# Streaming 1,792 spare columns per step through TensorE in an LSTM's two pauses

### What does this kernel compute?

```python
def step(carry, xp):               # xp: one row of x @ W_ih.T + b_ih + b_hh
    h, c = carry                   # 256 values each
    gates = xp + h @ W_hh.T        # 1,024 values
    i, f, g, o = jnp.split(gates, 4, axis=-1)
    c = jax.nn.sigmoid(f) * c + jax.nn.sigmoid(i) * jnp.tanh(g)
    h = jax.nn.sigmoid(o) * jnp.tanh(c)
    return ((h, c), h)
```

### Which lines change?

`stream(n)` is a matmul of the first n columns of the high weights against one of their blocks, written to PSUM bank 7, which nothing reads in this stage. Each step issues two of them (512 and 256 columns) between the identity matmuls and the wait for h, and two (512 each) behind the last products. Nothing waits for their results; they stand in TensorE's program order.

```diff
+                    def stream(n):
+                        m(pb[7][:, 0:n], w_hi[:, 0, 0, :], w_hi[:, :, :, :].rearrange("p k g m -> p (k g m)")[:, 0:n],
+                          start=True, stop=True, skip_group_check=True)
+
                     def step(b, u, r):
                         t = b * P + u
                         e.wait_ge(summed[3], t + 1)
                         for n in range(4):
                             m(bG[n][:, 0:KD * SUMS].rearrange("p (h c) -> p c h", c=SUMS)[:, 2:SUMS, :], ident_b[:, :],
                               xp[r][:, :, u, n * KD:(n + 1) * KD], start=True, stop=False, skip_group_check=True)
+                        stream(512)
+                        stream(256)
                         e.wait_ge(h_first, t + 1)
                         for n in range(3):
                             low(n)
```

### What does the profiler show before the change?

How to read it: one execution, slowest core, us unless ns; L and a number is a source line. 1 busy time by engine, 2 the same in 40 slices (tenths; PEclk the granted TensorE clock), 3 DMA queues, 4 the chain that set the end, 5 groups by cost and what they waited for, 6 DMA issues and landing times. The chain is left out here.

```text
span 20949.9 us, 649726 instructions
## 1 busy us (share of the span) xinstructions
PE 13774.8 (66%) x241581; PEld 10304.3 (49%) x241582; DVE 11011.0 (53%) x66810; ACT 7125.2 (34%) x36969; POOL 3542.6 (17%) x4947
## 2 busy tenths in 40 slices
PE   0201777775777777777777777777777763556999
PEld 0100334554666666666666666666666652333344
DVE  7201666665555555555555555555555565443222
ACT  0001772112444444444444444444444431001111
POOL 1555665551000000000000000000000002660000
PEclk9999997665555555555555555555555556667999
DMA  0000002221000000000000000000000001230000
GB/s 21 12 1 4 1 1 54 70 71 22 3 3 3 3 3 3 3 3 3 3 3 3 3 3 3 3 3 3 3 3 3 3 3 41 89 89 20 4 3 4
DMA packets 177015, 303.61 MB, mean 14 GB/s; under 512 B 87956, under 2 KB 118000, under 8 KB 173682
## 3 DMA queue, kind: packets, MB, share of 16 engines
q0 software_dynamic: 131664, 225.03, 4.1%
q1 hardware_dynamic: 42530, 40.21, 0.6%
HBM read 242.27 MB, written 22.75 MB: 13 GB/s over the span
## 5 line engine op out<-in xcount | busy, mean ns | idle before, releaser
L874 PE MATMUL bank<-h_parts,w_lo 128*128 128x1 f16 x100000 | 4539.1, 167 | 1674.1 <-DVE h_parts L990 1674.1
L978 DVE TENSOR_REDUCE gate_in<-bank 128x2 f32<-128x10 f32 x25000 | 3374.2, 166 | 2728.1 <-PE bank L880 2728.1
L874 PEld LDWEIGHTS bank<-h_parts,w_lo 128*128 128x128 f16 x100000 | 3647.7, 105 | 2225.5 <-DVE h_parts L990 2194.7
L880 PE MATMUL bank<-h_parts,w_hi 128*128 128x2 f16 x100000 | 4204.4, 166 | 0.0
L880 PEld LDWEIGHTS bank<-h_parts,w_hi 128*128 128x128 f16 x100000 | 3633.9, 104 | 0.0
L806 ACT ACTIVATE sig_f<-gate_in 128x2 f32<-128x2 f32 x6250 | 1272.8, 204 | 6103.4 <-DVE gate_in L978 6103.4
L888 PE MATMUL bank<-xp,ident_b 128*128 128x6 bf16 x25000 | 1733.4, 179 | 1656.5 <-DVE gate_in L978 1456.3
L888 PEld LDWEIGHTS bank<-xp,ident_b 128*128 128x128 bf16 x25000 | 1238.6, 109 | 2340.4 <-DVE gate_in L978 2125.4
L854 POOL COPY B<-h_rows 128x256 f32 (+1 forms) x49 | 19.4, 396 | 12095.6 <-DVE h_rows L991 12095.6
L990 DVE TENSOR_TENSOR h_parts<-sig_o,tan_c 128x2 f16<-128x2 f32 x6250 | 1026.1, 164 | 1680.9 <-ACT tan_c L814 1680.9
L516 PE MATMUL bank<-diag,ones 128*128 128x512 f32 x1664 | 910.3, 630 | 1418.0 <-ACT diag L502 1418.0
(11 more groups left out here) (271 smaller groups left out, 17071.8 us busy)
## 6 DMA issues: line engine op xcount, KB each, us to landing
ar_e<-ar_table,ar_idx POOLq DMA_INDIRECT x832, 2.2
rows<-gat_table,gat_idx POOLq DMA_INDIRECT x832
fe<-feat_table,f_idx POOLq DMA_INDIRECT x832, 2.7
sorted_edges<-stage POOLq DMA_INDIRECT x782, 2.1
gat_table<-hrow SPq DMA_DIRECT2D x49, 130.0 KB
feat_table<-B SPq DMA_DIRECT2D x1, 6272.0 KB, 19.7
X<-in_x SPq DMA_DIRECT2D x1, 6144.0 KB
out<-X SPq DMA_DIRECT2D x12, 512.0 KB
```

The lines of the kernel that those rows point to most:

```text
L874: m(bG[n][:, h * SUMS:h * SUMS + 1], w_lo[:, k, n * KD + h, :], h_parts[:, k, 0:1], start=False, stop=False, skip_group_check=True)
L880: ins = m(bG[n][:, h * SUMS:h * SUMS + 2], w_hi[:, k, n * KD + h, :], h_parts[:, k, :], start=False, stop=k == KD - 1, skip_group_check=True)
L978: v.tensor_reduce(gate_in[:, n, :], bG[n][:, 0:KD * SUMS].rearrange("p (h c) -> p h c", c=SUMS), AX.X, ALU.add).then_inc(summed[n], 1)
```

### What were the times without the change?

| what | value |
|---|---|
| median of 3 runs | 20,972.71 us (20,954.05 to 20,975.46) |
| profiled execution, its own time | 20,952.03 us |
| profiled execution, span | 20,949.9 us |
| mean granted TensorE clock | 0.637 |
| 1,000 us inside the LSTM (10,000 to 11,000): PE busy | 727.55 us |
| the same: DVE busy, ACT busy | 592.50 us, 451.54 us |
| the same: granted TensorE clock | 0.50 |
| the same: executions of the step | 513 |

### Faster or slower?

The kernel now needs 14.5% more time.

| | before | with the change |
|---|---|---|
| median, lowest to highest, us | 20,969.53 (20,954.05 to 20,975.46) | 23,978.76 (23,884.54 to 24,144.97) |
| ratio, 95% interval | | 1.1445 [1.1376, 1.1514] |
| profiled execution, span, us | 20,949.9 | 23,922.4 |
| LSTM, first to last gate sum (VectorE), us | 5,033.9 to 17,217.8 | 5,046.5 to 20,188.7 |
| the same per step (6,250 steps), us | 1.949 | 2.423 |

By the medians the kernel is 3,009 us slower. The two profiled executions are 2,972.5 us apart; of these the LSTM alone makes 15,142.2 - 12,183.9 = 2,958 us, and the rest of the kernel stayed nearly as it was.

What follows compares the result with a forecast made beforehand. The LSTM step was taken as a closed loop through TensorE, VectorE and ScalarE, 1.93 us, with all hanging on the granted clock. A gain of 6,250 x 0.12 = 750 us gave 20,220 us, range 19,650 to 24,950 us.

Steps and rivals of the forecast that it cites:

- That TensorE without a pause would be granted 2.4 GHz: LSTM stage: with the streams TensorE would never pause at 1.2 GHz, so a clock rise was held the likelier case.
- The case that the prediction held to be less likely: LSTM: one- or two-column products need not count as clock work; clock stays 1.2 GHz, 24,850 us; slower by over 0.2%: 0.41.
- That the clock comes out on one side or the other: LSTM clock makes two separate cases: 20,220 us at 2.4 GHz or 24,850 us at 1.2 GHz.
- The step at 1.2 GHz: LSTM at 1.2 GHz without pause: 32 products at 0.028 us, four identity matmuls, 1.49 us streams, about 2.55 us a step.
- The gain at 2.4 GHz: LSTM step: high products start 0.07 us earlier, first gate's products and drain lose 0.03 to 0.14 us; 0.12 us taken.
- That the streams roughly fit into both pauses at 2.4 GHz: LSTM pauses at 2.4 GHz: 1,024 columns (0.43 us) behind the last product, 768 (0.32 us) behind identity matmuls, both roughly fit.

### Why was the prediction wrong?

**The main cause.** The change made the kernel 14.45% slower (23,979 against 20,970 us) because the LSTM ran most of its time at a granted TensorE clock of 0.50, 1.2 GHz, where the 1,792 streamed columns do not fit into TensorE's pauses. A step without work on the next block's input projection took 2.45 us there instead of 1.93, and the first recurrent products (`low`, which need the first half of h) started 0.55 us after that half was ready instead of 0.06. At 1.00 the same step took 1.89 us. The mean granted clock of the stage was 0.60, so that about four fifths of the time went by at the slow level; over all kinds of step, the mean was 2.58 us at 0.50 and 1.93 us at 1.00, against 1.95 us before. What shows that it was this and not the streams as such: one more stream of 512 columns, 2,304 in all, brought the clock to 0.98 and the kernel to 21,367 us, 2,612 us faster than the change, with more work; and 1,024 columns, in whichever of the two ways they were placed, which fit at 1.2 GHz, left a step without projection work at exactly 1.93 us.

**That TensorE without a pause would be granted 2.4 GHz: this step failed.** The prediction read from the gather stage, where the clock stood at 1.00 after a stretch with TensorE busy 3.38 of 3.41 us, that the clock would rise for a TensorE without a pause. It had no pause, and the clock was at 0.50 in stretches with TensorE busy 10.00 of 10.00 us. The row that the step rested on was of another kind of work:

```profile
18592.97 3.78 PE L1267 MATMUL bank<-fe,hot 128*128 128x256 f32 x8 [2.04 <-DMA fe<-feat_table,f_idx]
```

Each of these matmuls streamed 256 columns; in the LSTM, 32 of some 40 matmuls a step stream one or two. Whether that difference is what kept the clock down was not tested by itself. The case that the prediction held to be less likely named it (products of one or two columns need not count as work for the clock) and gave slower a chance of 0.41. The page before spoke for it too: TensorE was busy for 728 of 1,000 us of the LSTM, and the clock stood at 0.50. By the Trainium skill ("TensorE: Matmul & The Clock Gate", What's actually happening) the slow clock is the default and activity releases it. The traces agree in the direction: the mean clock of the stage was 0.50 with 1,024 added columns a step, 0.60 with 1,792 and 0.98 with 2,304.

**That the clock comes out on one side or the other: wrong too.** The prediction weighed two pure cases, 20,220 and 24,850 us. The clock switched to and fro within the stage, and a fifth of the time at 1.93 us a step with four fifths at 2.58 us makes 1 / (0.2 / 1.93 + 0.8 / 2.58) = 2.42 us, between the two cases. That is why the time is inside the range, on the side that was held to be less likely.

**The step at 1.2 GHz: mechanism right, size off by 0.10 us.** For the case that the clock stays low, the prediction added up 2.55 us for a step that TensorE fills without a pause; 2.45 was measured in a step without projection work. The mean at this level was 2.58 us, since the steps with projection work overflow further; these were not in the sum. So it was luck that 2.55 us is close to the mean: one error was nearly made up for by the other. How much the steps with projection work matter was seen with 512 columns in each pause: 606 us over the kernel before, 585 of them in these steps, and 177 us after the stream behind the products had been left out in them (they are 41 of 128).

**The gain at 2.4 GHz: mis-sized, 0.04 us instead of 0.12.** The prediction let the high products (they need both halves of h) start 0.07 us earlier, right behind the second half of h, and let the first gate's products and their drain, the time to their result, lose 0.03 to 0.14 us. Measured at 1.00, the high products started 0.32 us behind the low ones instead of 0.34, since the twelve low ones ahead of them hardly got faster, and the first gate's sum started 0.27 us behind them instead of 0.28. The weight loads of these twelve, before at 0.50, and then with the change at 1.00:

```profile
10000.65 0.40 PEld L874 LDWEIGHTS bank<-h_parts,w_lo 128*128 128x128 f16 x12 [0.39 <-DVE h_parts L990]
```

```profile
8510.53 0.37 PEld L874 LDWEIGHTS bank<-h_parts,w_lo 128*128 128x128 f16 x12 [0.35 <-DVE h_parts L998]
```

They took 0.40 us at 0.50 and 0.37 us at 1.00; less the last one's 0.105 and 0.096 us, that is 26.8 and 24.9 ns from one to the next. The Trainium skill ("TensorE: Matmul & The Clock Gate", Wait — 56ns, not 53.3ns?) says that the spacing of matmuls never falls below about 25 ns however few columns they have; the trace agrees with its 24.9 ns. So even at full clock and with no overflow about 6,250 x 0.04 = 250 us, 1.2%, was all that there was to win, an estimate from these steps, against a loss of 0.52 us in each step without projection work at the slow clock. Neither of the runs near full clock got below the kernel before: 21,367 us with 2,304 columns throughout, and 21,343 us with 1,792 of them kept in the steps with projection work, where the clock was 0.94.

**That the streams roughly fit into both pauses at 2.4 GHz: right.** There the low products started 0.06 us after h, as before. Of the steps with projection work, the one with a gate's bias row took longer at 1.00 too, 2.18 us.

**What stays open:** why the clock changes where it does. In the trace of the change it rose 153 times within the stage, each time in a step with projection work, and fell 153 times, 106 of them in the step right behind a gate's bias row. With 2,304 columns 34 of its 57 falls lay in that step too, and 21 in the last step of a block. Nothing in the projection's own matmuls was varied, so what in them moves the clock isn't shown, and no run kept the clock at 1.00 for the whole stage.

### What carries over to other kernels?

Before buying a higher clock with filler work, measure what the critical instructions gain from it at both levels; products of one or two columns, each with a weight load of its own, came 26.8 ns apart at the slow level and 24.9 at the fast one, 7% less. Filler in an engine's program order is free only while it ends before the next wait does at the clock that is granted now, not the one hoped for, and a filler that misses can cost more than ten times what a hit gives (here 0.52 us against 0.04). Count the room in every kind of step, those with side work among them, and remember that pauses of a loop share their room forwards: at 1.2 GHz, 1,024 columns behind the products cost nothing in a step without projection work, and only 768 columns ahead of the wait for h cost 0.17 us.

### What did the runs show of the hardware that was not expected?

- More work made the kernel faster: 1,792 columns a step took 23,979 us at a mean granted clock of 0.60 in the stage, 2,304 columns 21,367 us at 0.98.
- A TensorE that the profile calls busy for 10.00 of 10.00 us was granted 0.50 or 1.00 in neighbouring stretches of the same loop. The granted clock rose only in steps that also carried projection work (153 of 153 times).
- Reads and PSUM writes of 1,024 streamed columns a step into a spare bank did not lengthen the path: a step without projection work stayed at 1.93 us, and the median gate sum beside them at 168 ns.
- The kernel with the clock switching was also the one with the widest spread, 23,884.54 to 24,144.97 us (1.1%), against 0.1% for the kernel before, whose stage stood at 0.50 throughout.
